# Turning the last graph's attention weights on TensorE instead of by transfer

### Which function is being tuned?

```python
q = (x @ Wq.T).reshape(B, N, NUM_HEADS, HEAD)
k = (x @ Wk.T).reshape(B, N, NUM_HEADS, HEAD)
v = (x @ Wv.T + bv).reshape(B, N, NUM_HEADS, HEAD)
a = jnp.einsum('bnhd,bmhd->bhnm', q, k) * SCALE + encoding_bias[:, None, :, :]
a = jax.nn.softmax(a, axis=-1)
o = jnp.einsum('bhnm,bmhd->bnhd', a, v).reshape(B, N, HIDDEN)
return o @ Wo.T + bo
```

### What does the change do?

For the last pair's second graph (j = 1, p = 3, s = 5) the steps dt10, dt11 and dt12 are gone. A step tr turns the block on TensorE, eight f16 transposes of 128 x 128 into one PSUM bank read as f16 (1,024 columns); a step tc copies it to eT on ScalarE (tc10, tc12), or td on VectorE (td11). An f16 identity is made once at the start. Waits go by which way a block was turned. The lists of all five engines are redrawn over the whole kernel; below are their ends, with the new functions.

```diff
 "sync":
-        "dt02.5.2 dt12.5.2 dt10.5.2 dt11.5.2 dt01.5.3 dt00.5.3 dt02.5.3 dt10.5.3 dt11.5.3 dt12.5.3 st0.5.0 st1.5.0 "
-        "st0.5.1 st0.5.3 st0.5.2 st1.5.1 st1.5.2 st1.5.3"
+        "dt10.5.2 dt00.5.2 dt11.5.2 dt12.5.2 dt01.5.3 dt02.5.3 dt00.5.3 st0.5.0 st0.5.1 st1.5.0 st1.5.1 st1.5.2 "
+        "st0.5.3 st0.5.2 st1.5.3"
 "tensor":
-        "pv1.5.1@1 wo0.5.0@4 sc1.5.3@2367 pv0.5.2@0 wo1.5.0@2 OT0.5.1@5 pv1.5.2@3 wo0.5.1@5 OT0.5.2@0 OT1.5.1@1 "
-        "OT1.5.2@3 pv0.5.3@6 wo1.5.1@1 OT0.5.3@0 wo0.5.2@3 pv1.5.3@0 wo0.5.3@4 OT1.5.3@2 wo1.5.2@5 wo1.5.3@4"
+        "sc1.5.3@0127 wo0.5.0@4 wo1.5.0@3 pv0.5.2@2 OT0.5.1@6 pv1.5.2@7 OT1.5.1@5 wo0.5.1@6 tr10.5.3@0 OT1.5.2@7 "
+        "OT0.5.2@2 tr11.5.3@5 tr12.5.3@1 wo1.5.1@0 pv1.5.3@1 pv0.5.3@6 wo1.5.2@7 OT1.5.3@3 OT0.5.3@6 wo0.5.2@2 "
+        "wo0.5.3@6 wo1.5.3@3"
 "scalar":
-        "ph12.5.2 Oh0.5.0 ph10.5.2 ph11.5.2 sn0.5.3 Oh1.5.0 vh.5.3 ex01.5.3 ph01.5.3 ex00.5.3 ex02.5.3 sn1.5.3 "
-        "ph02.5.3 ex10.5.3 Oh0.5.1 ph10.5.3 ex11.5.3 ex12.5.3 ph12.5.3 Oh1.5.1 Oh0.5.2 Oh1.5.2 Oh0.5.3 Oh1.5.3"
+        "ph11.5.2 Oh1.5.0 ex12.5.2 vh.5.2 ph12.5.2 sn0.5.3 Oh0.5.0 ex02.5.3 ex01.5.3 ph01.5.3 ph02.5.3 ex00.5.3 "
+        "vh.5.3 sn1.5.3 ex10.5.3 ph10.5.3 Oh0.5.1 ex11.5.3 ex12.5.3 Oh1.5.1 ph12.5.3 tc10.5.3 tc12.5.3 Oh1.5.2 "
+        "Oh0.5.2 Oh0.5.3 Oh1.5.3"
 "vector":
-        "pf0.5.2 ab12.5.3 Ol0.5.1 pn0.5.2 pr1.5.2 dh11.5.3 pf1.5.2 dl11.5.3 pn1.5.2 dl12.5.3 Ol1.5.1 Ol0.5.2 pr0.5.3 "
-        "pf0.5.3 pn0.5.3 Ol1.5.2 wf1.5.0 Ol0.5.3 wf1.5.1 wf0.5.0 pr1.5.3 pf1.5.3 pn1.5.3 wf0.5.1 wf0.5.3 wf0.5.2 "
-        "Ol1.5.3 wf1.5.2 wf1.5.3"
+        "Ol0.5.1 pr1.5.2 pr0.5.2 dl00.5.3 pf1.5.2 dh11.5.3 pf0.5.2 pn1.5.2 pn0.5.2 Ol1.5.1 dl12.5.3 td11.5.3 wf0.5.0 "
+        "wf1.5.0 wf0.5.1 Ol1.5.2 pr1.5.3 pf1.5.3 wf1.5.1 pn1.5.3 pr0.5.3 pf0.5.3 pn0.5.3 Ol0.5.2 Ol0.5.3 wf0.5.2 "
+        "Ol1.5.3 wf1.5.2 wf0.5.3 wf1.5.3"
 "gpsimd":
-        "pl11.5.2 vw.5.3 pl01.5.3 pl00.5.3 pl02.5.3 pl10.5.3"
+        "pl11.5.2 pl12.5.2 vw.5.2 pl01.5.3 pl02.5.3 vw.5.3 pl10.5.3 pl11.5.3"
...
+        def turned_parts(j, c, s, p):
+
+            return of(f"tr{j}{c}", s, p).bitcast(F16)
...
+        def by_tensor(j, c, s, p):
+
+            return (f"tr{j}{c}", s, p) in nth
...
+                elif base == "tc":
+
+                    c = int(digits[1])
+                    act.wait_ge(done["tr"], nth[f"tr{digits}", s, p])
+                    if (s, p) != (2, 0):
+                        act.wait_ge(done["pv"], nth[f"pv{j}", *before(s, p)])
+                    last = hi_part(eT[:, j, c, :, :, :].rearrange("p l r i -> p (l r i)"), turned_parts(j, c, s, p), 1.0)
+                    last.then_inc(done["tc"], 1)
...
+                elif base == "tr":
+
+                    c = int(digits[1])
+                    pe.wait_ge(*made(f"ph{digits}", s, p))
+                    pe.wait_ge(*made(f"pl{digits}", s, p))
+                    pe.wait_ge(ident_h_ready, 1)
+                    for k in range(2):
+                        for r in range(R):
+                            at_col = (k * R + r) * P
+                            last = nc.tensor.transpose(turned_parts(j, c, s, p)[:, at_col:at_col + P],
+                                                       er[:, j, c, k, r, :], ident_h[:, :])
+                    last.then_inc(done["tr"], 1)
...
                     for c in range(C):
-                        pe.wait_ge(turned[j][c], turn(s, p))
+                        pe.wait_ge(*parts_turned(j, c, s, p))
```

More of the change, by code:

```diff
@@ L185 @@
 STEPS = {engine: parse(text) for engine, text in SCHEDULE.items()}
-BY_GRAPH = ("sc", "ma", "sn", "ab", "ex", "ph", "pl", "dh", "dl", "pv", "pr", "pf", "pn", "OT", "Oh", "Ol", "wo", "wf")
+BY_GRAPH = ("sc", "ma", "sn", "ab", "ex", "ph", "pl", "dh", "dl", "tr", "tc", "td", "pv", "pr", "pf", "pn", "OT", "Oh", "Ol", "wo", "wf")
 def signal_of(kind):
@@ L207, with reader_of @@
 nth, TOTAL = number_signals()
-def reader_of(kind, s):
+def reader_of(kind, s, p):
     base, digits = kind.rstrip("0123456789"), kind[len(kind.rstrip("0123456789")):]
@@ L222, in reader_of @@
         return base + ("b" if s == 2 else "l")
+    if base == "tr":
+        return next(k + digits for k in ("tc", "td") if (k + digits, s, p) in nth)
     return {"T": "Tl", "hl": "hlb", "hr": "hrb", "hs": "hsb", "hh": "hhb", "ml": "mll", "mr": "mrl", "sc": "ma", "pv": "pn", "OT": "Ol",
@@ L232, in banks_before @@
         for b in banks:
-            last[b] = reader_of(kind, s), s, p
+            last[b] = reader_of(kind, s, p), s, p
     return before
@@ L272, in build @@
         ident = sb("ident", [P, P])
+        ident_h = sb("ident_h", [P, P], F16)
         m_ge = sb("m_ge", [P, P])
@@ L324, in build @@
         stored = sem("stored")
+        ident_h_ready = sem("ident_h_ready")
         cleared, ident_ready, masks_ready, fills_ready = (sem("cleared"), sem("ident_ready"), sem("masks_ready"),
@@ L355, in before, with turns, parts_read, parts_turned @@
             return (s, p - 1) if p else (2, PAIRS - 1)
-        def turn(s, p):
-            return 16 * (p + 1 + (PAIRS if s == 5 else 0))
+        def by_tensor(j, c, s, p):
+            return (f"tr{j}{c}", s, p) in nth
+        def turns(j, c, s, p):
+            return 16 * sum(not by_tensor(j, c, a, b) for a in HEADS for b in range(PAIRS) if (a, b) <= (s, p))
+        def parts_read(j, c, s, p):
+            if by_tensor(j, c, s, p):
+                return done["tr"], nth[f"tr{j}{c}", s, p]
+            return turned[j][c], turns(j, c, s, p)
+        def parts_turned(j, c, s, p):
+            if by_tensor(j, c, s, p):
+                return made(f"tc{j}{c}", s, p)
+            return turned[j][c], turns(j, c, s, p)
         def made(kind, s, p):
-            on_vector = {"pl": "dl", "ph": "dh"}[kind[:2]] + kind[2:]
+            on_vector = {"pl": "dl", "ph": "dh", "tc": "td"}[kind[:2]] + kind[2:]
             kind = on_vector if (on_vector, s, p) in nth else kind
@@ L574, in _ @@
             nc.vector.memset(val_lo[:, :, :, :, HD:HD + 1], 0.0).then_inc(fills_ready, 1)
+            v.wait_ge(ident_ready, 1)
+            nc.vector.tensor_copy(ident_h[:, :], ident[:, :]).then_inc(ident_h_ready, 1)
             BIASED = {"hlb": "bl", "hrb": "br", "hsb": "bs", "hhb": "bh", "vb": "bv"}
@@ L767, in _ @@
                     last.then_inc(done["ab"], 1)
+                elif base == "td":
+                    c = int(digits[1])
+                    v.wait_ge(done["tr"], nth[f"tr{digits}", s, p])
+                    if (s, p) != (2, 0):
+                        v.wait_ge(done["pv"], nth[f"pv{j}", *before(s, p)])
+                    last = nc.vector.tensor_copy(eT[:, j, c, :, :, :].rearrange("p l r i -> p (l r i)"),
+                                                 turned_parts(j, c, s, p))
+                    last.then_inc(done["td"], 1)
                 elif base == "dh":
@@ L772, in _ @@
                     if (s, p) != (2, 0):
-                        v.wait_ge(turned[j][c], turn(*before(s, p)))
+                        v.wait_ge(*parts_read(j, c, *before(s, p)))
                     last = nc.vector.tensor_copy(part_of(er, j, c, 0), scores_of(j, c))
@@ L958, in _ @@
                     if (s, p) != (2, 0):
-                        act.wait_ge(turned[j][c], turn(*before(s, p)))
+                        act.wait_ge(*parts_read(j, c, *before(s, p)))
                     last = hi_part(er[:, j, c, 0, :, :].rearrange("p r i -> p (r i)"),
```

### What does the profiler show before the change?

The page is one execution under the profiler, slowest core; times in us unless marked ns, Lnnn a source line. Parts: engine busy times, 40 slices in busy tenths (PEclk is TensorE's granted clock), DMA queues, the critical chain, the costliest instruction groups (busy, mean ns, idle before and its releaser), DMA issues.

```text
span 365.4 us, 9143 instructions; the slowest of 8 cores (362.2 to 365.4 us)
## 1 busy us (share of the span) xinstructions
PE 330.4 (90%) x3440; PEld 246.3 (67%) x3440; DVE 285.7 (78%) x932; ACT 260.5 (71%) x575; POOL 229.1 (63%) x274
## 2 busy tenths in 40 slices
PE   0789999999999699889999899999999889989696
PEld 0556666666657367657778779877887658767464
DVE  3657869786697588997888577387488899999985
ACT  2578487856543579898997457567767679999960
POOL 4233655867887977878968552215546677999810
PEclk9999999999999989989999999999999989999999
DMA  7855332302014000894467503320200001777984
GB/s 199 214 153 190 88 109 54 91 2 65 2 22 131 0 4 2 146 152 90 85 157 145 97 4 110 120 70 0 67 2 1 2 2 25 130 111 103 168 167 172
DMA packets 57500, 31.53 MB, mean 86 GB/s; under 512 B 51696, under 2 KB 54000, under 8 KB 57456
## 3 DMA queue, kind: packets, MB, share of 16 engines
q1 hardware_dynamic: 55440, 23.68, 31.6%
q10 hardware_dynamic: 2016, 7.28, 6.6%
HBM read 16.79 MB, written 1.57 MB: 50 GB/s over the span
## 4 chain that ended last, share of the span: by engine, by line
PE 41%; DVE 17%; POOL 16%; ACT 13%; DMA 5%; issue 3%; SPq 3%; ACTq 0%; DVEq 0%; POOLq 0%
PE psum L995 13%; PE psum L997 12%; PE psum L996 12%; DVE scores L757 4%; ACT scores L951 4%; PE psum L1023 3%; ACT work L839 3%; SPq L417 3%; POOL rstd L463 2%; POOL er L557 2%; DVE stats L592 2%; DMA stage_w<-weights 2%; POOL aT_m L506 2%; DMA eT<-er 2%; ACT er L828 2%
## 5 line engine op out<-in xcount | busy, mean ns | idle before, releaser
L995 PE MATMUL psum<-w_hi,hT_hi 128*128 128x384 f16 x264 | 87.3, 331 | 4.4 <-DVE hT_lo L579 1.7
L996 PE MATMUL psum<-w_lo,hT_hi 128*128 128x384 f16 x264 | 87.0, 329 | 0.0
L997 PE MATMUL psum<-w_hi,hT_lo 128*128 128x384 f16 x264 | 86.9, 329 | 0.0
L995 PE MATMUL psum<-hT_hi,w_hi 128*128 128x256 f16 x288 | 79.3, 276 | 3.0 <-DVE work L799 1.0
L997 PE MATMUL psum<-hT_hi,w_lo 128*128 128x256 f16 x288 | 79.3, 275 | 0.0
L996 PE MATMUL psum<-hT_lo,w_hi 128*128 128x256 f16 x288 | 79.2, 275 | 0.0
L951 ACT ACTIVATE scores<-scores,max_h 128x128 f32<-128x128 f32 x192 | 59.5, 389 | 0.2
L551 POOL TENSOR_TENSOR p_lo<-work,p_hi 128x768 f16<-128x768 f32 x24 | 40.7, 1698 | 28.9 <-ACT p_hi L828 28.9
L557 POOL TENSOR_TENSOR er<-scores,er 128x512 f16<-128x512 f32 x37 | 43.2, 1180 | 11.4 <-ACT er L828 9.7
L828 ACT ACTIVATE p_hi<-work 128x768 f16<-128x768 f32 x32 | 26.6, 836 | 20.8 <-DVE work L628 9.9
L628 DVE SCALAR_TENSOR_TENSOR work<-psum,row 128x768 f32<-128x768 f32 x36 | 34.1, 950 | 9.3 <-PE psum L997 6.8
(11 more groups left out here) (125 smaller groups left out, 874.0 us busy)
## 6 DMA issues: line engine op xcount, KB each, us to landing
stage_w<-weights ACTq DMA_DIRECT2D x10, 576.0 KB, 3.8
stage_w<-weights SPq DMA_DIRECT2D x9, 576.0 KB, 4.9
x_cur<-x SPq DMA_DIRECT2D x4, 384.0 KB, 6.8
out<-work SPq DMA_DIRECT2D x8, 192.0 KB, 2.0
row<-rows SPq DMA_DIRECT2D x1, 960.0 KB, 6.8
eT<-er SPq DMA_TRANSPOSE x48, 3.4
row<-rows SPq DMA_DIRECT2D x1, 576.0 KB, 13.2
row<-rows ACTq DMA_DIRECT2D x1, 576.0 KB, 3.9
```

The source lines that it names most:

```text
L995: nc.tensor.matmul(dst, lhs[0], rhs[0], start=first, stop=False)
L996: nc.tensor.matmul(dst, lhs[0], rhs[1], start=False, stop=False)
L997: return nc.tensor.matmul(dst, lhs[1], rhs[0], start=False, stop=last)
```

### What were the times without the change?

| | |
|---|---|
| time, median of 3 runs | 369.63 us (369.45 to 370.02) |
| the profiled execution's time | 367.1 us |
| its span, slowest core (all: 362.2 to 365.4) | 365.4 us |
| TensorE matmul busy | 330.4 us (90%) |
| VectorE busy | 285.7 us (78%) |
| ScalarE busy | 260.5 us (71%) |
| GpSimd busy | 229.1 us (63%) |
| transfers eT<-er | 48 issues, median 3.4 us to land |

### What was predicted before the run?

TensorE was taken to bound the tail; a block ready 1.3 to 2 us earlier, mostly paid back by 1.3 to 2.6 us of transposes and one more wo product behind, left 0.8 us gain: 368.8 us, range 365.2 to 372.0.

### Faster or slower?

Change in run time: +0.94%.

The changed kernel took 373.93 us (median of 7 runs, 371.21 to 391.67) against 370.02 us (7 runs, 369.45 to 415.03) in the same session. The ratio is 1.0094, 95% interval 1.005 to 1.0138, so the changed kernel is about 3.5 us slower.

What follows compares the result with a forecast made beforehand.

Steps and rivals of the forecast that it cites:

- half a clock that might come or go: All engines' redrawn orders: the clock loss at 345 to 350 us (0.66 granted) can come or go with them.
- The tail is full of TensorE work: Last 20 us: TensorE hardly rests, with only 0.64 us free in 15 us from 345 to 360 us.
- the shorter path: Tail, three transfers removed: block ready 1.3 to 2 us earlier, mostly paid back by 1.3 to 2.6 us of transposes.
- The prices: Tail: eight transposes take 0.4 to 0.9 us, 24 add 1.3 to 2.6 us, a copy at most 1.24 us.
- The sum: Whole kernel: a small net gain of 0.8 us, to 368.8 us; chance of faster 0.47.
- The rival named: Tail: transposes wait for weights, hold up wo products; 1.3 to 2.6 us added, 371.5 us; slower overall had chance 0.33.

### Why was the prediction wrong?

The forecast was 368.8 us, a small gain, with 372.0 us as the upper end. The kernel became 0.94% slower.

**Main cause, and the step that failed.** The prediction took the redrawn lists outside the tail as neutral but for half a clock that might come or go. This term, put at about nothing, is the step that failed: in the profiled executions it came to 5.0 us by the start of the last stage. ScalarE's new list issues the load of weight 13 at 182.6 us instead of 196.9 us, while two turning transfers of the other attention stage are under way. On the slowest core these landed 7.0 and 8.7 us after their issue instead of 3.4 and 3.3 us, TensorE waited 2.9 us for the second, and went on at a granted clock of 0.75 in the 5 us from 195 us on. With this load, that of weight 14 and the cast that reads the latter moved behind the transfers, and nothing else, the changed kernel went from 1.0094 to 0.9979 of the time before (0.9954 to 1.0004). With the one load moved to the early place in the old kernel, that kernel took 1.0081 (1.0054 to 1.0108) of its time. Both directions agree, so this is shown and not only argued.

The Trainium skill, "DMA: Bandwidth & Descriptors", section "Issuing engines are not separate DMA queues", says that transfers begun by different engines run on the same 16 DMA engines and interleave. By that rule ScalarE's load and SyncE's transfers can slow each other; the trace agrees, with 8.7 against 3.3 us for the same transfer.

**The tail is full of TensorE work, and the shorter path is paid back.** Right. With both loads moved, the changed kernel ends pv1.5.3, the product that reads the changed blocks, 10.8 us behind its last masked scores (before: 13.2); yet the last output row ends 18.8 us behind them (18.5). Part of those 2.4 us is only its place in the list, as the product of the pair's other graph now stands behind it and ends at 353.8 us. What the path gains stands behind it again as products.

**The prices.** Right: eight transposes took 0.45 to 0.61 us where 0.4 to 0.9 was expected, the 24 together 1.60 us (1.3 to 2.6), a copy on ScalarE 1.01 us (at most 1.24).

**The sum.** Wrong by its sign, through the term named above and not through its part for the tail: from the first transposes of stage 5 to the last output row the changed kernel takes 83.7 us against 84.0 (median of the cores), and 83.3 us with both loads moved. That the forecast gain of 0.8 us lies near this is in part luck. The old kernel with one load moved, its last stage untouched, shows 83.2 us there, so such a difference of single executions says little; and the reason given was not the right one. The prediction saw that the last product with the values could start at about 356.5 us by the transfers, but not that it did not wait for them: in the old order it runs straight behind an output product, with TensorE busy for 5.00 of 5 us. In that order the shorter path gives nothing and the transposes are a loss: with the three blocks turned by TensorE there, the kernel took 1.005 (1.0028 to 1.0072) of its time, 1.85 us more. From the first transposes of stage 5 to the last output row it takes 85.5 us; the changed kernel's 83.7 us, with the same transposes, shows that its new order of the last stage makes up for them.

**The rival named, that transposes hold up ready output products.** This did not happen: on the changed kernel's slowest core TensorE rests for 0.22 us of the 10 us from 355 to 365. That its 371.5 us was nearer to the measured time is luck; the loss has another cause.

**What stays open.** With only the early load moved, the changed kernel is still at 1.0034 (1.0004 to 1.0064). Its trace puts this ahead of the last stage: the first transposes of stage 5 end at 279.3 us instead of 277.7, and from there to the last output row it takes 83.0 us (before: 84.0). The load of weight 14, still beside two transfers, is the likely cause, as moving it too brings 0.9979; but this also removes a collision that the old kernel paid for, and how much the rest of the redrawn lists adds or saves in the middle of the kernel was not tried.

### What carries over to other kernels?

When a change comes with a redrawn schedule, read every list for what moved, far from the change too, and look first at loads that are needed late and were moved early: beside latency-bound transfers on the critical chain they cost more than they save. Before a transfer is replaced by engine work, check that somebody waits for it; if the next engine is full, the replacement's own busy time is the whole effect. Ends of the same named steps in both traces, stage by stage, show where two schedules part.

### What did the runs show of the hardware?

A plain 576 KB load beside 256 KB turning transfers (128 x 1024 f16) from another queue stretched their landing: the last two transfers of a pair took 3.1 to 3.4 us undisturbed, and 4.8 to 10.2 us over the cores of the two kernels with the early load. Waits of TensorE of 2.9 and 4.0 us ended in 5 us windows at a granted clock of 0.91 and 0.61, and the next windows had 0.75 and 0.70. So the loss is larger than the wait: the step behind the first of these waits (mr.3.1) ended 4.6 us behind the product that had waited, instead of 2.9 us on the slowest core before. Eight f16 transposes back to back take 0.45 us, 56 ns each, while the record of each one shows 219 ns. The copy of 1,024 f16 columns out of PSUM took 0.69 us on VectorE and 1.01 us on ScalarE.
